# TensorE's routed expert blocks: a loop of eight blocks with one register load per pass, in place of an unrolled program

### What is the reference?

```python
x_flat = x.reshape(T, D)                      # T = 4096 tokens, D = 128
shared = silu(x_flat @ shared_w1.T) @ shared_w2.T          # hidden width 512
top_k_gates, top_k_idx = jax.lax.top_k(x_flat @ gate_w.T, 2)
top_k_gates = jax.nn.softmax(top_k_gates, axis=1)
gates = zeros((T, 8)).at[arange(T)[:, None], top_k_idx].set(top_k_gates)
h = jnp.einsum('td,ehd->teh', x_flat, experts_w1)
expert_out = jnp.einsum('teh,edh->ted', silu(h), experts_w2)
selected = jnp.einsum('ted,te->td', expert_out, gates)
return (shared + selected).reshape(B, S, D)   # then added to x
```

### What was edited?

PE's 40 routed blocks were written out, five passes of eight; now the first four passes are a hardware loop, with the pass number in a register, and the fifth is written out. The wait values, which were constants, are computed from that register in the loop. Where each block loaded its own table entry, a pass loads eight entries and the next two at once; two are loaded ahead of the loop, for the units that run ahead, and the last pass loads eight.

```diff
-            def weights_of(j):
-                return pe.value_load(w_col[0:1, one(j)], min_val=0, max_val=E * HID)
+            def weights_of(first, count):
+                cols_at = slice(first, first + count) if isinstance(first, int) else bass.ds(first, count)
+                return nc.values_load_multi_w_load_instructions(w_col[0:1, cols_at], engines=[mybir.EngineType.PE],
+                                                                min_val=0, max_val=E * HID)[1]
...
             def routed(i, end):
+                col = weights_of(i * LB, LB if end else LB + (AHEAD + BU - 1) // BU)
                 for m in range(LB * BU):
                     b, q = (m + AHEAD) // BU, (m + AHEAD) % BU
-                    if q == 0 and not (end and b >= LB):
-                        col[i * LB + b] = weights_of(i * LB + b)
                     if end and b >= LB:
                         shared_up(N1 + m + AHEAD - LB * BU)
                     else:
-                        routed_up(i, b, q, col[i * LB + b])
-                    routed_down(i, m // BU, m % BU, col[i * LB + m // BU])
+                        routed_up(i, b, q, col[b])
+                    routed_down(i, m // BU, m % BU, col[m // BU])
...
-                        if m % BU == 0:
-                            col[m // BU] = weights_of(m // BU)
+                            col = weights_of(0, (AHEAD + BU - 1) // BU)
                         routed_up(0, m // BU, m % BU, col[m // BU])
...
-            for i in range(BLOCKS // LB):
-                routed(i, i == BLOCKS // LB - 1)
+            with pe.Fori(0, BLOCKS // LB - 1) as i:
+                routed(i, False)
+            routed(BLOCKS // LB - 1, True)
```

More of the change, by code:

```diff
@@ L1370, in shared_before @@
                             pe.wait_ge(tables_ready, 2)
-                        if m % BU == 0:
-                            col[m // BU] = weights_of(m // BU)
+                            col = weights_of(0, (AHEAD + BU - 1) // BU)
                         routed_up(0, m // BU, m % BU, col[m // BU])
                     shared_down(n)
-            col = {}
             most_steps(pe, step, setup)
```

### Where does the old version spend its time?

One profiled execution on the slowest core, in us unless ns is written; L12 is line 12 of the kernel. 1 busy time (PEld: TensorE's weight loads), 2 busy tenths in 40 slices (PEclk: granted clock), 3 DMA queues, 4 the chain that ended last, 5 costly groups with the idle time before them and its releaser, 6 DMA issues.

```text
span 646.5 us, 18282 instructions
## 1 busy us (share of the span) xinstructions
PE 484.7 (75%) x5670; PEld 404.3 (63%) x5670; DVE 469.4 (73%) x1397; ACT 400.3 (62%) x766; POOL 339.4 (52%) x486
## 2 busy tenths in 40 slices
PE   4487878787868687757866875658578999999961
PEld 1276667675766576646755764545356888888841
DVE  3258798989898999886878679564565666666644
ACT  2156677666766676653755654346646888888850
POOL 2223454355345534425697785660071788888842
PEclk9977799879998999885878886676778999999995
DMA  3553433443473457323453600272042344444249
GB/s 98 117 112 87 111 88 89 95 98 94 82 130 87 93 79 130 83 51 79 76 122 94 138 30 25 63 204 62 24 118 52 84 90 89 87 79 92 53 114 277
DMA packets 166702, 61.08 MB, mean 94 GB/s; under 512 B 116547, under 2 KB 163415, under 8 KB 166628
## 3 DMA queue, kind: packets, MB, share of 16 engines
q1 hardware_dynamic: 161968, 51.65, 36.2%
q0 software_dynamic: 4640, 8.48, 4.8%
q10 hardware_dynamic: 20, 0.01, 0.0%
HBM read 28.40 MB, written 23.28 MB: 80 GB/s over the span
## 4 chain that ended last, share of the span: by engine, by line
PE 34%; DVE 22%; issue 17%; POOL 12%; SPq 5%; DMA 5%; ACT 4%; DVEq 1%; POOLq 0%; ACTq 0%
PE bank L1302 7%; PE bank L1315 6%; DVE p_lo L351 3%; POOL listed L532 3%; DVE O_tok L881 3%; POOL results L612 2%; DVE x1n L799 2%; DVE m_bf L896 2%; POOL rstd L521 2%; PE bank L1241 2%; PE bank L1154 2%; PE bank L1260 2%; PE bank L1246 2%; PE bank L1172 2%; PE bank L1279 2%
## 5 line engine op out<-in xcount | busy, mean ns | idle before, releaser
L985 DVE TENSOR_TENSOR h_lo<-h,h_hi 128x512 f16<-128x512 f32 x112 | 77.3, 692 | 47.1 <-ACT h_hi L740 46.7
L896 DVE TENSOR_REDUCE m_bf<-bank 128x4 bf16<-128x512 f32 x128 | 87.0, 681 | 33.4 <-PE bank L1260 28.9
L675 ACT ACTIVATE p<-bank 128x512 f32<-128x512 f32 x128 | 76.1, 595 | 55.1 <-POOL p_lo L351 24.5
L1315 PE MATMUL bank<-W_hi,h_hi 128*128 (+1 forms) x448 | 84.2, 224 | 13.4 <-DVE h_lo L985 13.4
L351 POOL TENSOR_TENSOR p_lo<-p,p_hi 128x512 f16<-128x512 f32 x48 | 58.0, 1208 | 62.9 <-ACT p_hi L680 62.7
L612 POOL DMA_INDIRECT results<-y_sb,row_info x80 | 79.3, 991 | 19.4 <-issue 16.2
L532 POOL DMA_INDIRECT listed<-rows_of,row_no x64 | 65.2, 1019 | 40.7 <-DVE row_no L869 24.7
L737 ACT ACTIVATE h<-bank 128x512 f32<-128x512 f32 x112 | 66.8, 597 | 30.0 <-PE bank L1302 25.7
L680 ACT ACTIVATE p_hi<-p 128x512 f16<-128x512 f32 x128 | 80.6, 630 | 5.5
L1315 PE MATMUL bank<-W_hi,h_lo 128*128 (+1 forms) x448 | 83.9, 224 | 0.0
L1315 PE MATMUL bank<-W_lo,h_hi 128*128 (+1 forms) x448 | 83.9, 224 | 0.0
(11 more groups left out here) (195 smaller groups left out, 1354.3 us busy)
## 6 DMA issues: line engine op xcount, KB each, us to landing
k_rows<-k_parts SPq DMA_DIRECT2D x32, 256.0 KB, 2.7
Ks<-k_rows SPq DMA_DIRECT2D x128, 64.0 KB
ctx_in<-in_ctx SPq DMA_DIRECT2D x16, 256.0 KB, 3.1
Qs<-q_rows SPq DMA_DIRECT2D x128, 32.0 KB
w_in<-in_L_ffn_experts_w SPq DMA_DIRECT2D x16, 256.0 KB, 3.9
yt<-results SPq DMA_DIRECT2D x16, 256.0 KB, 5.2
x_all<-in_x SPq DMA_DIRECT2D x16, 128.0 KB, 2.9
q_rows<-q_parts SPq DMA_DIRECT2D x16, 128.0 KB, 1.9
```

The source lines that it names most:

```text
L675: act.activation(p32[:, s % 2, :], T_ps[s % 2][:, :], ACT.Exp, scale=XSCALE).then_inc(exp_done, 1)
L896: dve.tensor_reduce(m_bf[:, slot, :], M_ps[s % 2][:, :].rearrange("p (n k) -> p n k", k=SK), AX.X, ALU.max).then_inc(max_done, 1)
L985: dve.tensor_tensor(h_lo[k % RING][:, :], h32[k % RING][:, :], h_hi[k % RING][:, :], ALU.subtract).then_inc(hlo_done, 1)
L1315: last = pe.matmul(y[:, t * D:t * D + D], hh[k % RING][:, cols], ww[:, w(c)], start=(first and c == 0 and t == 0 and m == 0), stop=(end an ...
```

### What were the times without the change?

| what | before |
|---|---|
| time, median of three runs | 648.71 us |
| the profiled execution: its time, and its span | 648.4 us, 646.5 us |
| instructions in the span | 18282 |
| PE busy over the span | 484.7 us (75%) |
| 520 to 540 us: PE, VectorE, ScalarE, GpSimd busy | 19.24, 13.42, 16.71, 16.93 of 20 us |
| granted TensorE clock, each 20 us from 500 to 620 us | 1.00 |
| chain of waits: first `up` of a block, at 506.65 and 23 blocks later at 574.46 us | 2.95 us for a block |
| PE's waits for another engine, 496 to 617 us | ScalarE, 1.9 us in 11 waits |

### What was predicted before the run?

PE was taken to bound the routed blocks: 7.1 us saved at block edges, 1 us lost to register waits and 1 us to edges and longer loads; GpSimd caps the gain at 5.6 us, 4.5 us after edges: 644.2 us (638 to 651).

### Did it help?

New time over old: 1.0158, so slower.

The changed kernel takes 658.83 us (median of ten executions, 654.37 to 660.58), the kernel before 648.13 us beside it (ten, 642.47 to 649.85): a ratio of 1.0158, 95% interval 1.0123 to 1.0192. It is slower by some 10.7 us.

A forecast was written before the change was run, and what follows sets the result against it.

The forecast's parts named there:

- PE bounds the routed blocks, and the hole at a block's edge is the register load: Routed blocks: PE 96% busy, 2.95 us a block; the edge step loses 0.21 us, mostly to the register load.
- One load is one cost, so 6 loads for 40 save 34 holes, and longer loads and loop edges cost 1 us together: Block edges: some 34 holes of 0.21 us go, 7.1 us saved; edges and longer loads take back 1 us.
- A loop edge costs little: PE's looped passes: four passes through a loop edge, counted with the longer loads at 1 us in all.
- GpSimd's scatter caps the gain at 2.81 us a block: Routed blocks: GpSimd's scatter is nearly as slow as PE, so the end can gain at most 5.6 us.
- The way to the other side: Looped waits: unhidden register arithmetic, 0.15 us in each of 64 units, costs 9.6 us, giving about 653 us; slower 0.22.

### Why was the prediction wrong?

The forecast was 644.2 us (638 to 651), faster; measured were 658.83 us, 1.6% slower. **The main cause** is that each loaded table entry is followed by a range check on PE's sequencer (which does PE's register work and branches), 0.29 us each, and the change put ten of them and a load of 1.09 us in a row at the head of each pass. PE then stands still for 3.3 to 3.5 us behind each branch back (2.7 us at the first pass, 2.0 us at the last, with eight entries), 14.8 us in all, and loses 9.4 us more in the stretches of half clock behind; the block edges give back 12 us. With the checks alone taken away, loop and batched load kept, the kernel took 639.31 us, 1.1% below the kernel before. The pauses alone do not make the whole loss: with the program written out and the ten checked entries kept, they were 2.8 us or less, the clock stayed full behind them in the profiled execution, and six of ten executions stood only 0.45% above the kernel before (the other four took 657.59 to 658.45 us, and none of them was profiled).

- **PE bounds the routed blocks, and the hole at a block's edge is the register load: right, with its range check.** Without range checks the written-out kernel took 641.80 us, and the step from one matmul to the next at a block's edge fell to 0.05 or 0.06 us at most edges. The term was too small: I counted 0.21 us for 34 blocks, 7.1 us, from one edge with a step of 0.27 us, where such steps ran from 0.24 to 0.43 us. A block went from 2.95 to 2.65 us, 12 us for 40.
- **One load is one cost, so 6 loads for 40 save 34 holes, and longer loads and loop edges cost 1 us together: this step failed.** No row stood behind that 1 us, and it measured 14.8 us of pauses. The cost goes with entries, not with loads. There are 50 checks after the change (10 in each of four passes, 8 in the last, 2 ahead) and 40 before. What made a single one cheap is that the sequencer runs 0.6 to 0.9 us ahead of PE. In the kernel before, load and check of one entry (529.4 to 530.0 us) were mostly hidden behind the last matmuls, the last of which started at 529.97 us. In a row of ten only the first 0.9 us of 4.7 us are hidden. A batch of ten took the place of eight single loads a pass, and of eight chances to hide. The rows of the sequencer for the load's line, which show the check apart from the load, were in the trace before; the prediction rested on the engine's timeline alone.
- **A loop edge costs little: right by itself, wrong in company.** The branch took 0.21 to 0.23 us where it was taken and 0.08 us where it fell through. The Trainium skill, "Advanced Engine Details and Errata", section "Control Flow Timing", gives about 108 ns for a compare-and-branch; the taken one is twice that here, and the measurement decides. But the loop's register work stood in the same row as the checks: with the loop written out and ten entries at once the pauses were 2.8 us or less, in place of 3.3 to 3.5 us, and the time 652.46 us (648.49 us in the six of ten executions that the ratio takes).
- **Nothing of the clock was in the sum.** Each pause was followed by 3.4 to 5.8 us at a granted clock of 0.50 to 0.62 on average (1.2 GHz in place of 2.4 GHz for most of it), by estimate 9.4 us lost in all and so most of the net loss of the profiled execution. No run has the pauses without the fall of the clock and all else equal. The Trainium skill, "TensorE: Matmul & The Clock Gate", section "Part 1: The HAM clock gate", says that the clock is gated by how busy PE has been; the trace agrees that every fall in the routed blocks came behind a pause.
- **GpSimd's scatter caps the gain at 2.81 us a block: wrong.** I took one of its quickest blocks for its own pace, but the small marker operation in it, which waits for VectorE, seems to have held a wait still. When PE gave 2.65 us a block, GpSimd followed at 2.66 us with a marker of 0.21 us in place of 0.37 us.
- **The way to the other side** (register arithmetic for the looped waits, 0.15 us in each unit) came nearest to the time with 653 us, by luck, for its reason was wrong: inside a pass the units stood 0.05 to 0.06 us apart with all waits on registers. Such arithmetic does show where the sequencer isn't ahead: with the loop kept and entries loaded one by one, the step at a block's edge was 0.57 to 0.81 us in place of 0.24 to 0.43 us, and the kernel took 667.24 us.

Open stays what decides that the clock falls, and the length of the pause alone does not: behind 1.96 us it fell in the changed kernel and behind 2.25 us where the ten entries were loaded five and five, but in that same execution it stayed at 1.00 behind 2.51 us, and behind 2.77 us with the loop written out. Some 2 us of the routed stretch have no name.

### What carries over to other kernels?

Count what an engine's sequencer does for each value, not for each instruction of the program: a register load with bounds is a load and a check for every value, and the ten checks (2.9 us here) cost more than their load (1.1 us). Such work was nearly free here where each piece was about as short as the lead that the sequencer had over its engine (0.6 to 0.9 us); spread it over the program, or leave the check out where the table's values are known, before merging pieces. A batch that removes many small holes can turn them into one that is longer than their sum, and on PE it may cost again in the clock.

### What did the runs show of the hardware that I had not expected?

- A load of one table entry into a register took 0.30 us on PE's sequencer (median of 40), and in the changed kernel a load of eight 0.70 us and of ten 1.09 to 1.12 us. Where a pass loaded five and five, the first five took 0.59 to 0.68 us, the second five 1.24 to 1.36 us; why is open.
- A range check shows 0.146 + 0.018 us in the profile and takes 0.29 us of the sequencer.
- PE's clock can fall after work has resumed: PE was idle until 527.57 us at 1.00, worked half a microsecond at 1.00, and had 0.50 from 528.10 to 531.50 us. It fell behind a pause of 1.96 us, and stayed at 1.00 behind 2.77 us in another kernel.
